# Two value chunks and a turned context change places between two PSUM banks, and GpSimd's late work changes ticks

## The diff under test

In `plan_a` the order `k1a, cx0T, v1_1, v1_0, cx1T` becomes `k1a, v1_0, v1_1, cx1T`: the value chunk `v1_0` is computed at tick 5 in front of the turned context `cx0T`, which goes to bank B. In `plan_b` the chunk `v0_2` moves from tick 8, behind the last stage's product `out1`, to tick 7, ahead of it. ScalarE's reads move with them. On POOL the sums `K1 = KP + KS` move from tick 17 to tick 25, and the ten operations of the grid from ticks 18, 19, 20, 22 to ticks 17, 18, 19, 21.

```diff
-        plan_a += [("k1a", 1), ("cx0T", 1), ("v1_1", 1), ("v1_0", 1), ("cx1T", 3), ("k0a", -1), ("xn1T", 1), ("sh_up", 1), ("v0_1", -1), ("q0", -1),
+        plan_a += [("k1a", 1), ("v1_0", 1), ("v1_1", 1), ("cx1T", 3), ("k0a", -1), ("xn1T", 1), ("sh_up", 1), ("v0_1", -1), ("q0", -1),
...
-        plan_b += [("k1b", 1), ("v0_0", -1), ("out0", 1), ("out1", 3), ("v0_2", -1), ("gate", 1), ("xn0T", -1), ("v1_2", 1), ("xeT1", 1),
+        plan_b += [("k1b", 1), ("v0_0", -1), ("cx0T", 1), ("out0", 1), ("v0_2", -1), ("out1", 3), ("gate", 1), ("xn0T", -1), ("v1_2", 1), ("xeT1", 1),
...
-        GRID = {18: range(0, 3), 19: range(3, 5), 20: range(5, 7), 22: range(7, 10)}
+        GRID = {17: range(0, 3), 18: range(3, 5), 19: range(5, 7), 21: range(7, 10)}
...
                     if k == 5:
+                        values(A, PA, st, "v1_0", "wv1", 0, ctxT1).then_inc(A.full, 1)
                         pe.wait_ge(cx0_ready, mid.n(1, 1))
-                        transposed(A, PA, st, "cx0T", CX0[:, :, :].rearrange("p h d -> p (h d)"))
+                        transposed(B, PB, st, "cx0T", CX0[:, :, :].rearrange("p h d -> p (h d)"))
                     if k == 6:
-                        A.wait_read(pe, st, "cx0T")
+                        B.wait_read(pe, st, "cx0T")
...
-                    if k == 7:
-                        values(A, PA, st, "v1_0", "wv1", 0, ctxT1).then_inc(A.full, 1)
...
+                if prep and k == 7:
+                    values(B, PB, st, "v0_2", "wv0", 2, ctxT).then_inc(B.full, 1)
                 if tail:
...
                     if k == 8:
                         keys(A, PA, st, "k0a", "wk0", 0, ctxT).then_inc(A.full, 1)
-                        values(B, PB, st, "v0_2", "wv0", 2, ctxT).then_inc(B.full, 1)
...
-                        if k == 17:
+                        if k == 25:
                             wait(gp, s1_full, mid.n(NT, -NT))
                             linked(marks["k"])
                             for h in range(KC):
                                 nc.gpsimd.tensor_tensor(K1[mid.par][:, h, :], KP[:, h, :], KS[:, h, :], ALU.add).then_inc(k1_ready, 1)
...
-                        if k == 18 and att0:
+                        if k == 17 and att0:
                             gp.wait_ge(binade_ready, tail.n(1, 1))
```

More of the change, by code:

```diff
@@ L847, in work @@
                     if k == 5:
-                        read_tokens(A, PA, st, "cx0T", CXT0, bv0)
+                        read_values(A, PA, st, "v1_0", V1[mid.par], 0)
+                        read_tokens(B, PB, st, "cx0T", CXT0, bv0)
                     if k == 6:
                         read_values(A, PA, st, "v1_1", V1[mid.par], 1)
-                    if k == 7:
-                        read_values(A, PA, st, "v1_0", V1[mid.par], 0)
                     if k == 9:
@@ L865, in work @@
                     nc.scalar.activation(CT1[:, :, :].rearrange("p q n -> p (q n)"), C1[:, 0:NQ * TOK], ACT.Copy).then_inc(ct1_ready, 1)
+                if prep and k == 7:
+                    read_values(B, PB, st, "v0_2", V0[prep.par], 2)
                 if tail and k == 7:
@@ L870, in work @@
                         read(A, st, "k0a", [(K0[prep.par][:, 0, :], PA[:, 0:KEYS], bk0[:, 0:1])])
-                        read_values(B, PB, st, "v0_2", V0[prep.par], 2)
                     if k == 13:
```

## The computation

```python
x = x + xattn0(layernorm(x), ctx)   # keeps the top 32 of 361 scores per row: softmax over them, times V, times Wo, + bo
x = x + moe(layernorm(x))           # gate to 2 of 8 experts, hidden 352, relu squared, plus a shared expert
x = x + xattn1(layernorm(x), ctx)   # rotary turn of Q and K, full softmax, times V, times Wo
x = x + ffn(layernorm(x))           # blocks of 32 rounded to an fp6 grid, times the rounded weight, + bias
```

## Where the time went without the edit

| | before |
|---|---|
| time, median of 3 | 1146.64 us (1145.58 to 1149.34) |
| the profiled execution's own time | 1149.11 us |
| its span in the profile | 1146.9 us |
| PE busy | 958.1 us (84%) |
| DVE busy | 1000.3 us (87%) |
| ACT busy | 754.2 us (66%) |
| POOL busy | 730.7 us (64%) |
| granted PE clock, mean | 0.966 |

### One profiled run, no edit

How to read it: one execution, slowest core, us unless ns; L and a number is a source line. 1 busy time by engine, 2 the same in 40 slices (tenths; PEclk the granted TensorE clock), 3 DMA queues, 4 the chain that set the end, 5 groups by cost and what they waited for, 6 DMA issues and landing times.

```text
span 1146.9 us, 26039 instructions
## 1 busy us (share of the span) xinstructions
PE 958.1 (84%) x8388; PEld 648.9 (57%) x8388; DVE 1000.3 (87%) x3205; ACT 754.2 (66%) x1690; POOL 730.7 (64%) x1106
## 2 busy tenths in 40 slices
PE   5557798889888988889888988898888988888773
PEld 2324565665656666566656666565656666555542
DVE  3889999999999999999999999999999999994443
ACT  1655677686867767686867767686776767675631
POOL 2646564675776767676776767676776767665321
PEclk9779899999999999999999999999999999999975
DMA  6410100101010100101010000101010000000000
GB/s 214 130 60 6 31 19 15 33 15 38 15 34 18 35 5 15 37 14 38 15 34 18 26 14 14 38 15 38 14 35 18 22 18 15 22 15 21 9 1 7
DMA packets 25984, 33.84 MB, mean 30 GB/s; under 512 B 3539, under 2 KB 23291, under 8 KB 25851
## 3 DMA queue, kind: packets, MB, share of 16 engines
q1 hardware_dynamic: 25850, 32.18, 9.1%
HBM read 22.98 MB, written 1.64 MB: 21 GB/s over the span
## 4 chain that ended last, share of the span: by engine, by line
PE 54%; DVE 17%; ACT 16%; issue 9%; POOL 3%; DMA 0%; SPq 0%; ACTq 0%; DVEq 0%; another core or an unknown queue 0%; POOLq 0%
PE PA L457 14%; PE PB L457 11%; PE TB L504 9%; PE S L457 8%; DVE V L1149 7%; DVE R L1170 6%; PE S0a L457 4%; PE C L457 3%; PE S0b L457 3%; ACT PT L785 3%; ACT E L932 2%; ACT E L957 2%; ACT XE L894 2%; ACT ER L816 2%; PE PA L527 2%
## 5 line engine op out<-in xcount | busy, mean ns | idle before, releaser
L1170 DVE MATCH_REPLACE8 R<-V,R 128x361 f32<-128x361 f32 (+1 forms) x624 | 318.4, 516 | 0.0
L1149 DVE MAX8 V<-R 128x8 f32<-128x361 f32 (+1 forms) x624 | 300.2, 518 | 3.0
L1253 POOL TENSOR_TENSOR WT<-E,ER 128x361 f32<-128x361 f32 (+1 forms) x208 | 198.6, 960 | 120.9 <-ACT ER L816 120.0
L785 ACT ACTIVATE PT<-TB 128x384 f32<-128x384 f32 (+1 forms) x416 | 198.4, 477 | 94.0 <-PE TB L504 92.9
L457 PE MATMUL S<-K,QB 128*128 128x361 f32 (+1 forms) x424 | 163.5, 474 | 3.6 <-POOL QB L1227 3.6
L1079 DVE TENSOR_REDUCE nb<-S 128x1 f32<-128x361 f32 (+1 forms) x196 | 101.5, 518 | 64.7 <-PE S L457 64.6
L504 PE MATMUL TB<-ident_sb,WT 128*128 128x128 f32 (+1 forms) x624 | 105.1, 278 | 26.4 <-POOL WT L1253 25.5
L504 PE MATMUL TB<-ident_sb,E 128*128 128x128 f32 (+1 forms) x624 | 106.0, 279 | 25.3 <-ACT E L957 18.0
L816 ACT ACTIVATE ER<-R,nb 128x361 f32<-128x361 f32 (+1 forms) x208 | 123.0, 595 | 2.7 <-DVE R L1170 2.7
L957 ACT ACTIVATE E<-S,nb 128x361 f32<-128x361 f32 (+1 forms) x196 | 109.9, 561 | 13.3 <-DVE nb L1079 13.3
L457 PE MATMUL S0a<-K,QB 64*128 64x361 f32 (+1 forms) x216 | 96.1, 526 | 10.8 <-ACT E L932 10.1
(11 more groups left out here) (170 smaller groups left out, 2155.9 us busy)
## 6 DMA issues: line engine op xcount, KB each, us to landing
ctxT<-in_ctxT SPq DMA_DIRECT2D x32, 361.0 KB, 3.2
KS<-KP SPq DMA_DIRECT2D x32, 180.5 KB, 2.2
PT<-in_w_up SPq DMA_DIRECT2D x4, 704.0 KB, 6.0
PT<-in_w_down SPq DMA_DIRECT2D x8, 256.0 KB, 3.9
Xin<-in_x SPq DMA_DIRECT2D x16, 100.0 KB
QR<-QR SPq DMA_DIRECT2D x32, 50.0 KB, 1.8
out<-X SPq DMA_DIRECT2D x16, 100.0 KB
PT<-in_w_down SPq DMA_DIRECT2D x8, 96.0 KB, 4.2
```

The costliest lines, as they stand in the source:

```text
L785: last = nc.scalar.activation(dst, src, func if bias is None else ACT.Identity, **({} if bias is None else {"bias": bias}))
L1149: ins = nc.vector.max(out=V8[0:n, q, r, :], in_=src)
L1170: ins = nc.vector.match_replace(out=r_of(t)[0:n, :], in_to_replace=V8[0:n, q, r, :], in_values=src, imm_value=GONE)
L1253: nc.gpsimd.tensor_tensor(WT[q][0:n, 0:KEYS], E[ebuf(b, t)][0:n, :], ER[q][0:n, :], ALU.subtract).then_inc(w0_ready, 1)
```

## Forecast, written ahead of the run

VectorE and TensorE were taken to pace the steady part by turns. A TensorE lead of 1.5 us, counted as 1.1 us a step over about 13 steps, gave 14 us: 1132 us, between 1119 and 1147.

## Timing with the edit

Faster: a run takes 1.3% less time than it did.

The changed kernel took 1132.45 us (median of 4, 1129.8 to 1134.48) beside 1147.83 us for the kernel before (median of 4): ratio 0.9867, 95% interval 0.9846 to 0.9889. It is faster by 15.4 us; 1132 us was predicted.

A forecast was written before the change was run, and what follows sets the result against it.

The forecast's parts named there:

- Where the kernel can lose time: Steady part: only VectorE's wait for the second attention's scores counts, 27.7 us in 550 us, about 3.3 us a step.
- The lead of 1.5 us: Ticks 5 to 8: filling TensorE's waits of 1.0 and 0.56 us puts it some 1.5 us further at tick 9.
- Two thirds of the lead come out at VectorE: VectorE from tick 11 on: 1.1 us a step gained, the rest met by waits for other partners.
- About 13 full steps, so 14 us: Whole run: the gain of 1.1 us a step over about 13 full steps makes 14 us.
- Nothing for GpSimd: Grid's turn, wait 1.0 us a step: no gain counted, as the grid's last three operations stand behind a subtraction awaiting ScalarE.
- The way to a slower kernel: Key sums at tick 25 and earlier grid delay POOL's negated maxima, some 0.4 us a step: 1152 us; slower 0.14.

## Afterwards

### Why the prediction was right in time, and where its steps were off

The main cause: the two value chunks fill TensorE's waits of 1.0 and 0.56 us at ticks 5 to 8. TensorE reaches tick 9 1.77 us sooner, and VectorE waits less for the second attention's scores, so that a steady step fell from 64.79 to 63.14 us. With the bank moves alone the kernel took 1131.35 us, as fast as the full change (1132.45 us); with the moves on GpSimd alone it took 1148.88 us beside 1148.77 us before.

- **Where the kernel can lose time: right but for 0.3 us a step.** The forecast held that only VectorE's wait for those scores, 27.7 us in 550 us, counts. It fell to 17.5 us. In one step the idle time in front of the row maxima of ticks 11, 15 and 17 went from 0.63, 0.30 and 0.62 us to nothing, nothing and 0.39 us; those of ticks 19, 27 and 1 stayed (0.70, 0.46 and 0.46 us after). The 0.3 us are one small instruction on VectorE, which grew shorter without any wait (the last section).
- **The lead of 1.5 us: right, measured 1.77 us at tick 9.** It was added up from the two filled waits. The sum holds only for both chunks together. With the second attention's chunk at tick 5 alone the kernel gained nothing (1149.19 us): TensorE then waited 1.62 us for VectorE to read the last stage's product out of bank B. With the first attention's chunk at tick 7 alone it gained 8.7 us (1140.09 us).
- **Two thirds of the lead come out at VectorE: the step that missed.** It was put at 1.1 us a step (two thirds of 1.5 us are 1.0) and measured 1.65 us. Nearly all of the lead came out in every kernel timed: the chunk at tick 5 alone left a lead of 0 us and gained 0.03 us a step, the chunk at tick 7 alone 0.90 and 0.81 us, both 1.77 and 1.65 us. What VectorE did not take back at tick 11 it took back later. Idle time fell from 3.16 us a step, summed over six places, to 2.01 us. Counted from the start of the instruction in front, the row maxima of ticks 11, 15 and 17 come 0.71, 0.37 and 0.23 us sooner, 1.31 us in all. That is a little more than the idle time that went, as the maxima that no longer wait begin before the instruction in front has ended: at tick 11 at 544.54 us, beside an end at 544.47 + 0.15 = 544.62 us. The small instruction gives 0.30 us, and 0.04 us is spread over the rest of the step.
- **About 13 full steps, so 14 us: near the measured 15.4 us by luck.** The traces have 12 intervals at the steady pace, from the context at 209.49 us to the one at 987.31 us before, from 212.33 to 970.25 us after; they gain 777.82 - 757.92 = 19.9 us. Outside them the forecast counted nothing, but the first of these contexts comes 2.8 us later after the change, and the stretch behind the last is 2.2 us shorter, so the two spans differ by 19.3 us (1146.9 and 1127.6 us). The medians differ by only 15.4 us, because the traced execution of the kernel before was slower than its median (1149.11 beside 1147.83 us) and that of the changed kernel the fastest of its four (1129.8 beside 1132.45 us). What else differs between executions of one kernel at the start and the end stays open. So a gain per step that was put too low made up for a loss at the start that was left out and for the spread of the executions.
- **Nothing for GpSimd: right, but not for the reason given.** The reason was that the grid's last operations still stand behind a subtraction. The turn's wait of 1.0 us for the grid's result at tick 24 did go, and had no effect: the step is 63.12 us with the wait (bank moves alone) and 63.14 us without (the full change).
- **The way to a slower kernel did not come.** It held that the key sums at tick 25 and the earlier grid delay GpSimd's negated maxima by 0.4 us a step. With these moves alone VectorE's wait was 27.7 us as before, and the step 64.77 us.
- **The loss at the start was overlooked.** In the very first step nothing stands on TensorE between the first attention's two chunks `v0_0` and `v0_2`, now that `v0_2` is at tick 7, and both use bank B:

```profile
12.12 2.04 PE L457 MATMUL PB<-wv_sb,ctxT 128*105 128x256 f32 x4 [1.84 <-ACT V L785]
...
23.84 0.54 DVE L1149 MAX8 V<-S0a 128x8 f32<-128x361 f32 x1 [14.51 <-PE S0b L457]
```

TensorE stood 1.84 us for ScalarE's first read, in front of which ScalarE's `ACT_TABLE_LOAD` took 1.28 us; before, the keys in bank A filled that gap. VectorE's first maximum of the top 32 stands at 23.84 us, and at 21.52 us before. The other two kernels timed with `v0_2` at tick 7 have the wait of 1.84 us too, and their first maximum at 23.94 and 24.23 us; the two with it at tick 8 do not, and have it at 20.26 and 21.15 us.

### What to carry to other kernels

A gap on an in-order engine is worth filling only if the next thing it then reaches is ready: follow the freed time to the next wait that another engine's list sets, here a bank that VectorE empties at a fixed place, and move that use as well. Two waits on one engine's path need not add up: here the fills were worth nothing and 8.7 us alone, and 17.4 us together. Try each alone. A wait that stays on such an engine need not cost anything either, as the one of 1.0 us at the grid's turn did not. When work is moved to fill a gap of the steady state, look at the first step too, where the work that separated two uses of one bank is missing.

### What the runs showed that was not expected

VectorE's small `TENSOR_SCALAR` at line 1020 (100 x 8 elements) took 447 ns on average before and 146 ns after (groups of instructions, 350 to 900 us; busy us and mean ns behind the bar). Before, then after:

```profile
L1020 DVE TENSOR_SCALAR qs<-qs 100x8 f32<-100x8 f32 x9 | 4.0, 447 | 0.0
...
L1020 DVE TENSOR_SCALAR qs<-qs 100x8 f32<-100x8 f32 x9 | 1.3, 146 | 0.0
```

Before, GpSimd's subtraction ran beside it. One step, and an earlier one in which the two met later:

```profile
554.14 0.96 POOL L1253 TENSOR_TENSOR WT<-E,ER 128x361 f32<-128x361 f32 x1
554.67 0.46 DVE L1020 TENSOR_SCALAR qs<-qs 100x8 f32<-100x8 f32 x1
...
424.41 0.95 POOL L1253 TENSOR_TENSOR WT<-E,ER 128x361 f32<-128x361 f32 x1
425.10 0.29 DVE L1020 TENSOR_SCALAR qs<-qs 100x8 f32<-100x8 f32 x1
```

The subtraction ran to 555.10 us, and the small instruction, begun at 554.67 us, ended at 555.13 us. In the earlier step the subtraction ran to 425.36 us; the small instruction began at 425.10 us, nearer to that end, and ended at 425.39 us after only 0.29 us. After the change, it began at 548.43 us, behind one such subtraction (547.00 to 547.95 us) and 0.08 us ahead of the next (548.51 us). With the GpSimd moves alone it took 456 ns, with the bank moves alone 167 ns: what frees it is the order in which the two engines arrive, not a lighter GpSimd. The Trainium skill, "SBUF — State Buffer", section "Who interferes with whom", says that VectorE and GpSimd share a pair of SBUF ports as an exclusive lock, held for a whole instruction, and that a `tensor_scalar` can be among the instructions that take it. The trace before agrees: wherever the small instruction began beside the subtraction, it ended 0.02 to 0.03 us behind it, and in the last two steps, with GpSimd idle, it took 0.17 us (at 1104.90 and 1134.41 us).
